# Attention and feed-forward block on 8 cores: scores and weighted values as plain float32 matmuls, q scales spread by DMA, inputs laid out by partition

## The chip, the cores and the metric

The kernel runs on the 8 cores of one Trainium2 chip. The cores don't talk to each other. The metric is the device time of the slowest core in microseconds; the median of 3 runs of the kernel before is 209.06 us (208.68 to 211.0).

## What is computed

The input is 4 sequences of 512 tokens of width 256, with 32 query heads, 4 key/value heads, head size 128, and a feed-forward part of width 1024:

```python
xn = layernorm(x)                                 # over the last axis
q, k, v = xn @ Wq, xn @ Wk, xn @ Wv               # 32, 4, 4 heads of 128
q, k = rope(rms_norm(q, q_norm_w)), rope(rms_norm(k, k_norm_w))
scores = causal(einsum("bhqd,bhkd->bhqk", q, repeat(k, 8)) * 128 ** -0.5)
attn = softmax(scores) @ repeat(v, 8)
g = gelu(qdot(xn, w_gating[0])) * qdot(xn, w_gating[1])   # e4m3 inputs
out = x + attn @ Wo + qdot(g, w_linear)
```

## The kernel before

Two cores share a sequence: each computes keys and values of all 512 tokens and takes 64 queries of each of the four 128-token blocks, 256 queries in all. It is written for each engine by hand: every engine has its own list of steps in program order, and semaphores tie the lists together. An engine that waits holds up everything behind it on its list.

**Units.** Heads are worked on in 16 pairs (`NP`); pair n is two heads that share one key/value head. Four heads make a quad; a quad's queries come in two units of 128 rows, so there are 16 units u (`NU`). q unit u goes: `q_proj(u)` on TensorE (PE), squares on ScalarE (ACT), `q_rotate` and `q_mean_square` on VectorE (DVE), `q_add` and `q_power` on GpSimd (POOL), `q_transposes` on PE, and a copy out of PSUM. A pair n has four query tiles i = 0 to 3, of 128 rows (64 queries of two heads) against (i + 1) x 128 keys. A tile goes: `scores` (PE), `masked_min` (DVE: scales the scores by `q_scale`, adds the mask, keeps the row minimum), `softmax_exp` (ACT), `inverse` (DVE), `normalise` (POOL), `transposes` (PE), copy out of PSUM, and then, for the pair, `weighted_values`, `oT_copy` and `out_proj`.

**Two-part numbers.** Scores and weighted values are taken in three fp32r passes: each operand is split in a high part (a copy by ACT in fp32r) and a low part (the rest, a subtraction by DVE: `kt_low`, `v_low`, `q_low`, `pT_low`), and `three_pass` (L321 to L324) adds high x high, high x low and low x high. The tiles of 128 keys (L433, L480) are plain float32. `out_proj` (L494) and all transposes are plain float32 too. `q_proj` is three passes before and after.

**q scales.** A unit has its rows by token, the scores have them by (head, query). So `q_mean_square` (L727) is four small DVE instructions of 64 partitions, each of which moves a quarter to other partitions while it adds epsilon; `q_power` (POOL, L1238) then writes `q_scale` at once.

**The main loop.** After a head (loads, LayerNorm, first keys, values, quads and pairs 0 and 1) body t, for t = 1 to 16, does the scores of pair t + 1, the transposes of pair t, the weighted values and output projection of pair t - 1, q projection of unit t + 5, and now and then a piece of the key or feed-forward work. Bodies 12 to 16 have another order (`late_body`).

**Loads.** All are issued by SyncE (SP) in one list. In the head the tables come as separate loads: identity, cosines and sines of keys and queries, the two norm weights (each one row broadcast to 128 partitions) and the mask. `norm_weights` (L656) on DVE waits for both norm weights, and stands ahead of `x_copy(1)` (L641) in DVE's list.

## Time and profile before

| | |
|---|---|
| median of 3 runs | 209.06 us (208.68 to 211.0) |
| span of the profiled execution, its own time from the first to the last instruction of the slowest core (core 5) | 207.4 us |
| the other cores | 202.6 to 206.2 us |
| PE busy | 175.4 us (85%), 1013 matmuls |
| DVE busy | 176.4 us (85%), 487 instructions |
| ACT busy | 130.3 us (63%), 499 |
| POOL busy | 132.1 us (64%), 148 |
| chain that ended last | DVE 50%, PE 26%, issue 11%, DMA 6% |
| read from HBM | 14.02 MB |

Busy times of matmuls overlap one another, since the end of each is modelled; the distance from one matmul's start to the next tells what PE is taken up with. A plain float32 matmul that isn't a transpose stands in the trace as two MATMUL records. The chain is followed back from the last instruction to whatever released it. Rows are of core 5.

### The profile page before, as it was taken

To read this page: it belongs to the slowest core of one execution; us is meant where nothing else is said; L and a number is where in the kernel's file an instruction comes from. 1 tells how busy PE (TensorE), PEld (TensorE's weight loads), DVE (VectorE), ACT (ScalarE), POOL (GpSimd) and SP (SyncE) were. 2 spreads that over 40 slices of the span, in tenths; PEclk is the share of its full clock that TensorE was granted. 3 is DMA by queue.
4 is the path that set the end of the run, shared out by engine and by line. 5 is a ranking of instruction groups with operands and counts; after the bars stand their busy time and mean duration, and the time that the engine had idled before them with its cause. 6 is when DMAs were issued, how large, how long until landed. Compare 5 with 4: busy or idle time off the path is not lost.

```text
span 207.4 us, 3758 instructions; the slowest of 8 cores (202.6 to 207.4 us)
## 1 busy us (share of the span) xinstructions
PE 175.4 (85%) x1013; PEld 148.0 (71%) x1013; DVE 176.4 (85%) x487; ACT 130.3 (63%) x499; POOL 132.1 (64%) x148
## 2 busy tenths in 40 slices
PE   6435999984999979998988799988997779699993
PEld 2235888982887868887876688876987568569872
DVE  3407985779999999999999999998999998998562
ACT  2122866786787758686947396775878456457820
...
GB/s 141 166 128 229 295 222 116 101 0 3 2 101 2 2 104 135 67 3 101 155 51 3 152 0 51 31 127 25 26 95 9 0 0 32 71 5 0 0 0 51
DMA packets 11731, 14.51 MB, mean 70 GB/s; under 512 B 704, under 2 KB 8384, under 8 KB 11712
## 3 DMA queue, kind: packets, MB, share of 16 engines
...
q8 instruction: 8, 0.13, 0.3%
...
HBM read 14.02 MB, written 0.26 MB: 69 GB/s over the span
## 4 chain that ended last, share of the span: by engine, by line
DVE 50%; PE 26%; issue 11%; DMA 6%; ACT 4%; SPq 2%; DVEq 1%; ACTq 0%
DVE probs L755 9%; DVE q_meansq L727 8%; PE bank_y L494 6%; DVE pT_lo L778 6%; DMA norm_w<-in_k_w 6%; DVE wg L795 5%; DVE rope_a L660 4%; DVE rope_b L663 3%; DVE wf_pow L785 3%; PE bank_t L457 2%; DVE q_lo L738 2%; PE bank_o L324 1%; PE bank_o L323 1%; PE bank_o L322 1%; PE bank_q L322 1%
## 5 line engine op out<-in xcount | busy, mean ns | idle before, releaser
L1038 ACT ACTIVATE probs<-probs,exp_bias 128x512 f32<-128x512 f32 (+2 forms) x64 | 36.0, 565 | 27.7 <-DVE exp_bias L755 27.5
L1251 POOL TENSOR_SCALAR probs<-probs,inv_sum 128x512 f32<-128x512 f32 (+3 forms) x60 | 36.3, 612 | 25.3 <-DVE inv_sum L764 25.3
L755 DVE CUSTOM_DVE_ANT_0 probs<-bank_s,maskf,q_scale 128x512 f32<-128x512 f32 (+2 forms) x64 | 33.6, 539 | 5.2 <-PE bank_s L324 4.7
L457 PE MATMUL bank_t<-idf,probs 128*128 128x128 f32 x160 | 27.9, 281 | 10.0 <-POOL probs L1251 8.6
L494 PE MATMUL bank_y<-wo_sb,oT 128*128 128x256 f32 x128 | 32.2, 397 | 1.0 <-ACT oT L1065 1.0
L778 DVE TENSOR_TENSOR pT_lo<-bank_t,pT_hi 128x384 fp32r<-128x384 f32 (+1 forms) x64 | 28.5, 448 | 3.3 <-ACT pT_hi L1052 3.3
L457 PEld LDWEIGHTS bank_t<-idf,probs 128*128 128x128 f32 x160 | 19.4, 143 | 16.4 <-POOL probs L1251 12.2
L494 PEld LDWEIGHTS bank_y<-wo_sb,oT 128*128 128x128 f32 x128 | 24.5, 198 | 5.3 <-issue 1.9
L1244 POOL TENSOR_TENSOR rope_a<-rope_a,rope_b 128x512 f32<-128x512 f32 x16 | 20.6, 1288 | 9.3 <-DVE rope_b L663 9.3
L1052 ACT ACTIVATE pT_hi<-bank_t 128x384 fp32r<-128x384 f32 (+1 forms) x64 | 25.1, 417 | 1.1 <-PE bank_t L457 1.1
L1199 POOL TENSOR_TENSOR wq_lo<-wq_raw,wq_hi 128x512 fp32r<-128x512 f32 x16 | 20.5, 1286 | 6.0 <-ACT wq_hi L959 6.0
L322 PE MATMUL bank_s<-kt_hi,q_hi 128*128 128x512 f32 (+2 forms) x48 | 21.4, 445 | 1.7 <-DVE exp_bias L755 1.7
L727 DVE TENSOR_SCALAR q_meansq<-q_sumsq 64x2 f32<-64x2 f32 x64 | 21.7, 339 | 0.7
L1255 POOL TENSOR_TENSOR wf_raw<-wf_raw,wf_pow 128x512 f32<-128x512 f32 x12 | 16.4, 1363 | 4.7 <-DVE wf_pow L790 4.7
L322 PE MATMUL bank_o<-pT_hi,v_hi 128*128 128x512 f32 (+2 forms) x48 | 17.9, 373 | 0.0
L1238 POOL TENSOR_TENSOR q_scale<-q_meansq,neg_half 128x4 f32<-128x4 f32 x16 | 16.7, 1045 | 0.3 <-DVE q_meansq L727 0.3
L324 PE MATMUL bank_o<-pT_hi,v_lo 128*128 128x512 f32 (+2 forms) x48 | 16.8, 350 | 0.0
L323 PE MATMUL bank_o<-pT_lo,v_hi 128*128 128x512 f32 (+2 forms) x48 | 16.7, 348 | 0.0
L324 PE MATMUL bank_s<-kt_hi,q_lo 128*128 128x512 f32 (+2 forms) x48 | 16.6, 345 | 0.0
L323 PE MATMUL bank_s<-kt_lo,q_hi 128*128 128x512 f32 (+2 forms) x48 | 16.6, 345 | 0.0
L322 PE MATMUL bank_q<-wq_hi,xq_hi 128*128 128x512 f32 x28 | 12.9, 460 | 3.2 <-DVE rope_b L663 2.9
L1015 ACT ACTIVATE q_square<-bank_q 128x128 bf16<-128x128 f32 x56 | 14.5, 275 | 0.8 <-PE bank_q L324 0.8
...
## 6 DMA issues: line engine op xcount, KB each, us to landing
wq_raw<-in_wq SPq DMA_DIRECT2D x8, 512.0 KB, 3.8
wo_sb<-in_wo SPq DMA_DIRECT2D x8, 512.0 KB, 3.5
wf_raw<-in_w_gating SPq DMA_DIRECT2D x8, 256.0 KB, 7.4
wf_raw<-in_w_linear SPq DMA_DIRECT2D x4, 256.0 KB, 2.8
x_sb<-in_x SPq DMA_DIRECT2D x2, 256.0 KB, 3.1
wv_sb<-in_wv SPq DMA_DIRECT2D x1, 512.0 KB, 12.5
...
```

Source lines behind the costliest of these rows:

```text
L322: pe.matmul(bank_ap, a_hi, b_hi, start=first, stop=False)
L323: pe.matmul(bank_ap, a_hi, b_lo, start=False, stop=False)
L324: return pe.matmul(bank_ap, a_lo, b_hi, start=False, stop=last)
L457: mm = pe.transpose(bank_t[i % 2][:, to:to + P], probs[:, n % 2, first:first + P], idf[:])
L494: mm = pe.matmul(bank_y[:, c * C:(c + 1) * C], oT[:, n % 2, h, c * P:(c + 1) * P], wo_sb[:, k % 2, (2 * n + h) % WOC], start=(n == 0 and h ...
L727: i = dve.tensor_scalar(q_meansq[h * R0:(h + 1) * R0, u % 2, 2 * a:2 * a + 2], src, RMS_EPS * D, None, ALU.add)
L755: dve.tensor_tensor_reduce(probs[:, r, tri(i)], bank_s[i % 2][:, part_of_bank(i)], maskf[:, S - w:S], scale=q_scale[:, q % 3, i // 2, s:s ...
L778: dve.tensor_tensor(p_blocks(pT_lo, r, i, w), bank_t[i % 2][:, at:at + w * P].rearrange("p (j t) -> p j t", t=P), p_blocks(pT_hi, r, i, w) ...
L1038: act.activation(p, p, ACT.Exp, bias=exp_bias[:, n % 2, i:i + 1], scale=-1.0, accum_out=row_sum[:, n % 2, i:i + 1]).then_inc(exp_done[i], 1)
L1052: act.activation(p_blocks(pT_hi, r, i, w), bank_t[i % 2][:, at:at + w * P].rearrange("p (j t) -> p j t", t=P), ACT.Copy).then_inc(pT_hi_do ...
L1244: pool.tensor_tensor(rope_a[:, u % 2], rope_a[:, u % 2], rope_b[:, u % 2], ALU.add).then_inc(q_added, 1)
L1251: pool.tensor_scalar(p, p, inv_sum[:, n % 2, i:i + 1], 1.0, ALU.mult, ALU.mult).then_inc(probs_ready[i], 1)
```

## The change

- Scores and weighted values become one plain float32 matmul for each block of columns; keys, values, q and transposed probabilities are kept once, in float32, and all of `kt_low`, `v_low`, `q_low` and `pT_low` are gone from DVE.
- The transposes of a pair go in three groups (tile 3; tiles 2 and 0; tile 1) instead of four, each copied out by one ACT instruction (512, 512, 256 columns).
- `q_mean_square` is one DVE instruction over 128 partitions. `q_power` writes `q_rstd` by token, and `spread_scales(u)` on SP moves it to the rows of the scores with four DMAs of 64 x 2 numbers each. `masked_min` waits for those DMAs.
- The host lays every input out by partition. Identity, norm weights and key tables come in one load, query tables and mask in a second one. The mask is copied by a new DVE step, `mask_copy`, ahead of `x_copy(1)`.
- LayerNorm's statistics and power go by halves. Some steps of the head stand in another order: `x_copy(0)` of ACT ahead of the first `wq_copy`, and the key tables ahead of the first `wq_low` on POOL. `x_own` and `xq_low` take one instruction for a half instead of two.

```diff
+        kt = sb("kt", [P, KV, S])
+        v_sb = sb("v_sb", [P, NB, KV, D])
         rope_a = sb("rope_a", [P, 2, W4])
         rope_b = sb("rope_b", [P, 2, W4])
-        q0 = sb("q0", [P, 2, 4, R0])
-        q_hi = sb("q_hi", [P, 2, NB, 4, R0], F32R)
-        q_lo = sb("q_lo", [P, 2, NB, 4, R0], F32R)
+        qT = sb("qT", [P, 2, NB, 4, R0])
...
+        pT = sb("pT", [P, 2, 15, P])
...
+        q_rstd = sb("q_rstd", [P, NS, 4])
...
+            def spread_scales(u):
+                if not 0 <= u < NU:
+                    return
+                q, c, k = u // RT, u % RT, u % NS
+                sp.wait_ge(q_pow, u + 1)
+                if q >= 3:
+                    for i in (2 * c, 2 * c + 1):
+                        sp.wait_ge(min_done[i], 2 * (q - 2))
+                for h in range(2):
+                    for a in range(2):
+                        sp.dma_start(q_scale[h * R0:(h + 1) * R0, q % 3, c, 2 * a:2 * a + 2],
+                                     q_rstd[a * R0:(a + 1) * R0, k, 2 * h:2 * h + 2]).then_inc(q_scaled[k], 16)
...
+                sp.dma_start(x_sb[:, 2 * j:2 * j + 2], x[:, 2 * j:2 * j + 2]).then_inc(x_in[j], 16)
+            sp.dma_start(wk_sb[:, 0], wk[:, 0]).then_inc(wk_in[0], 16)
+            sp.dma_start(given[:, 0:7 * D], tables[:, 0:7 * D]).then_inc(tables_in[0], 16)
             load_wq(0)
-            load_tables(0, cos_k, sin_k, 0, NB)
-            for a, row in ((0, q_w), (1, k_w)):
-                sp.dma_start(norm_w[:, a], row.rearrange("(o d) -> o d", o=1).broadcast_to([P, D])).then_inc(norms_in, 16)
-            load_tables(1, cos_q, sin_q, NB, RT)
-            sp.dma_start(wv_sb[:], wv_rows).then_inc(wv_in, 16)
-            sp.dma_start(wk_sb[:, :, D:W4], wk_rows[:, :, D:W4]).then_inc(wk_in[1], 16)
+            sp.dma_start(given[:, 7 * D:10 * D], tables[:, 7 * D:10 * D]).then_inc(tables_in[1], 16)
+            sp.dma_start(wv_sb[:], wv).then_inc(wv_in, 16)
+            sp.dma_start(wk_sb[:, 1:KV], wk[:, 1:KV]).then_inc(wk_in[1], 16)
             load_wq(1)
-            sp.dma_start(maskf[:, S - P:S], mask).then_inc(mask_in, 16)
-            for i in range(WFR):
+            for i in range(2):
...
                 load_wf(i)
+            load_wq(2)
+            spread_scales(0)
+            spread_scales(1)
             load_wo(0)
-            load_wq(2)
...
+            spread_scales(2)
+            spread_scales(3)
+            spread_scales(4)
             for t in range(-1, LAST):
+                if t >= 1:
+                    spread_scales(t + 4)
                 if t % 2 == 0 and 3 <= t // 2 + 4 < NQ:
...
             def scores(n, i):
-                if i == 0:
-                    mm = pe.matmul(bank[:, part_of_bank(0)], q0[:, q % 2, 2 * pair:2 * pair + 2].rearrange("p h r -> p (h r)"), kt0[:, g],
...
-                    mm = three_pass(bank[:, 0:w], a_hi, a_lo, kt_hi[:, g, 0:w], kt_lo[:, g, 0:w], True, True)
+                a = qT[:, q % 2, i, 2 * pair:2 * pair + 2].rearrange("p h r -> p (h r)")
+                mm = pe.matmul(bank[:, part_of_bank(i)], a, kt[:, g, 0:w], start=True, stop=True)
...
+                for i, keys in (((3, (0, 1, 2, 3)),), ((2, (2, 1, 0)), (0, (0,))), ((1, (1, 0)),))[kind]:
+                    pe.wait_ge(probs_ready[i], n + 1)
+                    for at, j in enumerate(keys):
+                        first, to = tri(i).start + j * P, (at + (1 if i == 2 else 0)) * P
+                        mm = pe.transpose(bank[:, to:to + P], probs[:, n % 2, first:first + P], idf)
+                mm.then_inc(pT_ready[kind], 1)
...
             def weighted_values(n):
-                for j in range(NB - 1):
-                    keys = slice(4 * j * P, (3 * j + 4) * P)
-                    three_pass(bank_o[:, j * P:NB * P], v_hi[:, j, g], v_lo[:, j, g], pT_hi[:, r, keys], pT_lo[:, r, keys],
-                               j == 0, False)
-                mm = pe.matmul(bank_o[:, (NB - 1) * P:NB * P], v3[:, g], pT_last[:, r], start=False, stop=True)
+                for j in range(NB):
+                    mm = pe.matmul(bank_o[:, j * P:NB * P], v_sb[:, j, g], p_keys(r, j), start=(j == 0), stop=(j == NB - 1))
...
+            def ln_moments(half):
+                dve.wait_ge(x_in[half], 16)
+                for j in (2 * half, 2 * half + 1):
                     i = dve.bn_stats(bn[:, j], x_sb[:, j])
-                i.then_inc(ln_chain, 1)
-            def ln_moments():
-                dve.wait_ge(ln_chain, 1)
-                for j in range(NB):
+                i.then_inc(ln_stats, 1)
+                dve.wait_ge(ln_stats, half + 1)
+                for j in (2 * half, 2 * half + 1):
                     i = dve.bn_aggr(mv[:, j], bn[:, j])
-                i.then_inc(ln_chain, 1)
...
             def norm_weights():
-                dve.wait_ge(norms_in, 32)
-                for made, given, factor in ((2, 1, -float(D) ** 0.5), (3, 1, float(D) ** 0.5), (4, 0, -1.0)):
-                    i = dve.tensor_scalar(norm_w[:, made], norm_w[:, given], factor, None, ALU.mult)
+                dve.wait_ge(tables_in[0], 16)
+                for made, a, factor in ((0, 1, -float(D) ** 0.5), (1, 1, float(D) ** 0.5), (2, 0, -1.0)):
+                    i = dve.tensor_scalar(norm_w[:, made], given_w[a], factor, None, ALU.mult)
                 i.then_inc(weights_made, 1)
...
-                for h in range(2):
-                    for a in range(2):
-                        src = q_sumsq[a * R0:(a + 1) * R0, u % 2].rearrange("p (j h) -> p j h", h=2)[:, :, h]
-                        i = dve.tensor_scalar(q_meansq[h * R0:(h + 1) * R0, u % 2, 2 * a:2 * a + 2], src, RMS_EPS * D, None, ALU.add)
-                i.then_inc(q_ms, 1)
-
+                dve.tensor_scalar(q_meansq[:, u % 2], q_sumsq[:, u % 2], RMS_EPS * D, None, ALU.add).then_inc(q_ms, 1)
+            def mask_copy():
+                dve.wait_ge(tables_in[1], 16)
+                dve.tensor_copy(maskf[:, S - P:S], mask_in_tables).then_inc(mask_made, 1)
...
                 dve.wait_ge(scores_ready[0 if i == 2 else i], n + 1)
-                dve.wait_ge(q_pow, RT * q + i // 2 + 1)
+                u = RT * q + i // 2
+                dve.wait_ge(q_scaled[u % NS], 64 * (u // NS + 1))
...
-            def pT_low(n, i):
-                if not 0 <= n < NP:
-                    return
-                dve.wait_ge(pT_hi_done[0 if i == 2 else i], n + 1)
-                r, w, at = n % 2, min(i + 1, NB - 1), part_of_bank(i).start
-                dve.tensor_tensor(p_blocks(pT_lo, r, i, w), bank_t[i % 2][:, at:at + w * P].rearrange("p (j t) -> p j t", t=P),
-                                  p_blocks(pT_hi, r, i, w).bitcast(F32), ALU.subtract).then_inc(pT_lo_done[i], 1)
...
+            ln_moments(0)
+            ln_moments(1)
             centre(0)
             centre(1)
             norm_weights()
+            mask_copy()
             x_copy(1)
             xq_low(0)
             xq_low(1)
...
             def body(t):
                 masked_min(t + 1, 3)
-                pT_low(t, 3)
                 masked_min(t + 1, 2)
                 q_rotate(t + 4)
-                q_low(t + 3)
-                pT_low(t, 2)
                 inverse(t + 1, slice(2, 4))
                 masked_min(t + 1, 1)
                 masked_min(t + 1, 0)
-                pT_low(t, 0)
                 if t in wf_at:
                     wf_exponent(wf_at[t])
...
             def pT_copy(n, kind):
+                blocks = 2 if kind == 2 else NB
+                src = bank_t[1 - kind % 2][:, 0:blocks * P].rearrange("p (j t) -> p j t", t=P)
+                act.activation(p_blocks(n % 2, kind), src, ACT.Copy).then_inc(pT_done[kind], 1)
...
+                if u >= NS:
+                    pool.wait_ge(q_scaled[u % NS], 64 * (u // NS))
+                pool.tensor_tensor(q_rstd[:, u % NS], q_meansq[:, u % 2], neg_half[:], ALU.pow).then_inc(q_pow, 1)
...
-            ln_power()
+            ln_power(0)
+            ln_power(1)
+            rope_tables(norm_w[:, 0], norm_w[:, 1], ck, sk, key_cos, key_sin, NB)
             wq_low(0, 0)
             wq_low(0, 1)
-            rope_tables(2, 3, ck, sk, 0, NB)
-            rope_tables(0, 4, cq, sq, NB, RT)
+            rope_tables(given_w[0], norm_w[:, 2], cq, sq, query_cos, query_sin, RT)
...
```

On DVE, body 2 of the main loop (`pT_lo`, `q_lo`: low parts; `exp_bias` rows: the row minimum of `masked_min`; `wf_pow`: rounding of feed-forward weights) reads before:

```order
L660 TENSOR_TENSOR rope_a<-bank_q,cq 128x512
L663 TENSOR_TENSOR rope_b<-bank_q,sq 128x4x64 x2
L738 TENSOR_TENSOR q_lo<-bank_m,q_hi 128x256 x2
L778 TENSOR_TENSOR pT_lo<-bank_t,pT_hi 128x3x128
L764 RECIPROCAL inv_sum<-row_sum 128x2
L755 ISA probs,exp_bias<-bank_s,maskf,q_scale 128x256
L755 ISA exp_bias 128x1
L755 ISA probs,exp_bias<-bank_s,maskf,q_scale 128x128
L755 ISA exp_bias 128x1
L778 TENSOR_TENSOR pT_lo<-bank_t,pT_hi 128x128
L785 TENSOR_SCALAR wf_pow<-wf_raw 128x512
```

and with the change:

```order
L658 TENSOR_TENSOR rope_a<-bank_q,cq 128x512
L661 TENSOR_TENSOR rope_b<-bank_q,sq 128x4x64 x2
L743 RECIPROCAL inv_sum<-row_sum 128x2
L734 ISA probs,exp_bias<-bank_s,maskf,q_scale 128x256
L734 ISA exp_bias 128x1
L734 ISA probs,exp_bias<-bank_s,maskf,q_scale 128x128
L734 ISA exp_bias 128x1
L755 TENSOR_SCALAR wf_pow<-wf_raw 128x512
```

The low parts are gone and nothing takes their place.

On PE, from a body's first scores to its weighted values (`bank_s`: scores, `bank_t`: transposes, `bank_o`: weighted values), before:

```order
L322 MATMUL bank_s<-kt_hi,q_hi 128x512
L323 MATMUL bank_s<-kt_lo,q_hi 128x512
L324 MATMUL bank_s<-kt_hi,q_lo 128x512
L457 MATMUL bank_t<-idf,probs 128x128 x4
L322 MATMUL bank_s<-kt_hi,q_hi 128x384
L323 MATMUL bank_s<-kt_lo,q_hi 128x384
L324 MATMUL bank_s<-kt_hi,q_lo 128x384
L433 MATMUL bank_s<-kt,q 128x128
L457 MATMUL bank_t<-idf,probs 128x128 x4
L410 MATMUL bank_m<-idf,rope_a 128x128 x4
L322 MATMUL bank_o<-pT_hi,v_hi 128x512
```

and with the change:

```order
L445 MATMUL bank_s<-kt,qT 128x512
L471 MATMUL bank_t<-given,probs 128x128 x4
L445 MATMUL bank_s<-kt,qT 128x384
L445 MATMUL bank_s<-kt,qT 128x128
L471 MATMUL bank_t<-given,probs 128x128 x4
L424 MATMUL bank_m<-given,rope_a 128x128 x4
L487 MATMUL bank_o<-pT,v_sb 128x512
L487 MATMUL bank_o<-pT,v_sb 128x384
L487 MATMUL bank_o<-pT,v_sb 128x256
L487 MATMUL bank_o<-pT,v_sb 128x128
```

Three matmuls become one, in the same place.

On SP, in the head, with the change (`q_scale<-q_rstd`: the spreading DMAs, eight for two units):

```order
L262 DMA wq_raw<-in_wq 128x1024
L292 DMA q_scale<-q_rstd 64x2 x8
L268 DMA wo_sb<-in_wo 128x1024
L274 DMA wf_raw<-in_wf 128x512 x2
L278 DMA y_sb<-in_x 64x2x256 x2
L268 DMA wo_sb<-in_wo 128x1024
L262 DMA wq_raw<-in_wq 128x1024
L292 DMA q_scale<-q_rstd 64x2 x12
```

Loads that stand behind a spreading step now wait for `q_power` of that unit.

## Rows read from the trace of the kernel before

**Rows 1.** Stretches of 20 us: busy us (instructions) by engine, TensorE clock, DMA share

```profile
0.00:20.00 20.00, 10.03 (x39) 6.26 (x40) 7.61 (x24) 4.17 (x9) 6.57 (x11) 0.79 0.66 162
80.00:100.00 20.00, 18.80 (x114) 16.30 (x113) 19.79 (x59) 15.36 (x61) 14.91 (x18) 1.00 0.24 80
```

The engines stand in the order PE, PEld, DVE, ACT, POOL.

**Rows 2.** Chain that ended last, shares by engine

```profile
DVE 50%; PE 26%; issue 11%; DMA 6%; ACT 4%; SPq 2%; DVEq 1%; ACTq 0%
```

**Rows 3.** Timeline of PE, first scores of bodies 1 and 14

```profile
54.08 0.63 PE L322 MATMUL bank_s<-kt_hi,q_hi 128*128 128x512 f32 x1
...
185.73 0.63 PE L322 MATMUL bank_s<-kt_hi,q_hi 128*128 128x512 f32 x1
```

Columns: start us, us, engine and line, operation and tiles, count.

**Rows 4.** Groups of DVE by line and shape: busy us, mean ns, idle before

```profile
L727 DVE TENSOR_SCALAR q_meansq<-q_sumsq 64x2 f32<-64x2 f32 x64 | 21.7, 339 | 0.7
L778 DVE TENSOR_TENSOR pT_lo<-bank_t,pT_hi 128x384 fp32r<-128x384 f32 x32 | 17.6, 549 | 2.4 <-ACT pT_hi L1052 2.4
L778 DVE TENSOR_TENSOR pT_lo<-bank_t,pT_hi 128x256 fp32r<-128x256 f32 x16 | 6.6, 410 | 0.9 <-ACT pT_hi L1052 0.9
L778 DVE TENSOR_TENSOR pT_lo<-bank_t,pT_hi 128x128 fp32r<-128x128 f32 x16 | 4.5, 284 | 0.0
L738 DVE TENSOR_TENSOR q_lo<-bank_m,q_hi 128x256 fp32r<-128x256 f32 x24 | 9.3, 414 | 1.0 <-ACT q_hi L1030 0.9
L669 DVE TENSOR_SCALAR k_meansq<-k_sumsq 128x4 f32<-128x4 f32 x4 | 0.9, 226 | 0.1
```

**Rows 5.** Timeline of PE in body 6, at full clock

```profile
100.40 0.40 PE L322 MATMUL bank_q<-wq_hi,xq_hi 128*128 128x512 f32 x1
100.63 0.39 PE L323 MATMUL bank_q<-wq_lo,xq_hi 128*128 128x512 f32 x1
...
101.09 1.89 PE L494 MATMUL bank_y<-wo_sb,oT 128*128 128x256 f32 x8
...
103.51 0.60 PE L457 MATMUL bank_t<-idf,probs 128*128 128x128 f32 x4
...
104.12 0.34 PE L323 MATMUL bank_s<-kt_lo,q_hi 128*128 128x384 f32 x1
104.30 0.35 PE L324 MATMUL bank_s<-kt_hi,q_lo 128*128 128x384 f32 x1
```

**Rows 6.** Timeline of the head: loads, norm weights, second half of x, first q projection

```profile
2.68 0.47 SPq L260 DMA_DIRECT2D wq_raw<-in_wq  x1
...
4.64 0.99 SPq L293 DMA_DIRECT2D norm_w<-in_k_w  x1
...
9.76 1.15 ACT L959 ACTIVATE wq_hi<-wq_raw 128x512 fp32r<-128x512 f32 x2 [7.75 <-DMA wq_raw<-in_wq]
...
16.49 0.50 DVE L656 TENSOR_SCALAR norm_w<-norm_w 128x128 f32<-128x128 f32 x3 [7.91 <-DMA norm_w<-in_k_w]
...
19.37 0.77 PE L322 MATMUL bank_q<-wq_hi,xq_hi 128*128 128x512 f32 x1
```

**Rows 7.** Timeline of POOL, DVE and PE: first scales, first scores, a wait

```profile
26.52 1.27 POOL L1199 TENSOR_TENSOR wq_lo<-wq_raw,wq_hi 128x512 fp32r<-128x512 f32 x1 [0.32 <-ACT wq_hi L959]
...
28.98 1.99 POOL L1238 TENSOR_TENSOR q_scale<-q_meansq,neg_half 128x4 f32<-128x4 f32 x2
...
33.69 0.75 DVE L755 CUSTOM_DVE_ANT_0 probs<-bank_s,maskf,q_scale 128x512 f32<-128x512 f32 x1 [0.93 <-PE bank_s L324]
...
52.00 0.47 PE L322 MATMUL bank_q<-wq_hi,xq_hi 128*128 128x512 f32 x1 [2.61 <-DVE rope_b L663]
```

**Rows 8.** DMA issues: KB each, median us from issue to landing

```profile
wq_raw<-in_wq SPq DMA_DIRECT2D x8, 512.0 KB, 3.8
...
out_x<-y_sb SPq DMA_DIRECT2D x1, 256.0 KB, 2.2
...
maskf<-in_mask SPq DMA_DIRECT2D x1, 64.0 KB, 9.9
```

396 lines of the change are left out of this document (157 added, 239 removed).

## The prediction, written before the change was run

> **What bounds the kernel now.** I read the stretches of 20 us first. In the middle of the kernel DVE is busy 19.79 of 20 us at a TensorE clock of 1.00, ACT 15.36 and POOL 14.91 [rows 1]; PE shows 18.80, but its busy times overlap. The chain of waits agrees: half of the span stands on DVE and a quarter on PE [rows 2]. So from body 1 on DVE sets the pace, and PE is next. Then I took the main loop's marks: body 1 starts at 54.1 us and body 14 at 185.7 [rows 3]. That makes three stretches: a head of 54.1, bodies 1 to 13 with 131.6 (10.1 each), and a tail of 21.7 to the end of the span.
>
> Next, what PE is really taken up with, from the distance between starts at full clock [rows 5]: an fp32r pass of 512 columns 0.23, of 384 columns 0.18, of 256 by the same rate 0.12; a plain float32 matmul of 256 columns is two records, eight of which take 1.89 with 0.38 for the last, so (1.89 - 0.38) / 7 = 0.216 for each, 0.43 for the matmul or 1.69 ns a column; a transpose (0.60 - 0.27) / 3 = 0.109.
>
> **What the change takes from DVE.** Gone are pT_low, 17.6 + 6.6 + 4.5 = 28.7, and q_low, 9.3. q_mean_square, 64 x 339 ns = 21.7, becomes 16 instructions on 128 x 4, for which the row of k_meansq has 226 ns: 3.6 [rows 4]. The low parts of keys and values, eight instructions at the 549 ns of a pT_low of 384 columns or a little more, make 4.5 more. In all 60 us of DVE's 176. In a body it is 28.7/16 + 9.3/16 + 18.1/16 = 3.5 us, which leaves DVE about 6.4 of 9.9. DVE is no longer the bound.
>
> **What it gives to PE.** A pair's scores have 512 + 384 + 256 + 128 = 1280 columns. Before: 3 x (0.23 + 0.18 + 0.12) + 0.22 for the plain 128 = 1.81 us. After: 1280 x 1.69 ns = 2.16. The weighted values have the same columns, so a pair costs PE 0.7 us more. That a float32 matmul of 512 columns goes at the rate of one of 256 is an extrapolation: if it cost no more than a 512-column matmul that is bound by something fixed, it could only be cheaper, and at the cheapest (the three-pass price) the 0.7 is 0.
>
> **Bodies 1 to 13.** PE's packed work in a body is then 2 x 2.16 for scores and weighted values, 14 transposes at 0.109 = 1.5, six q passes at 0.23 = 1.4, eight records of the output projection at 0.216 = 1.7: 8.95. Thirteen bodies: 116.4, plus ten key or feed-forward pieces of about 0.44 (4.4), minus q projection in bodies 11 to 13 and one set of q transposes (4.6): 116. Before it was 116 - 13 x 0.7 = 107 of 131.6: PE spent some 25 us waiting, mostly for what DVE had not yet done. With the change no other engine needs as much for a body as PE: DVE 6.4, POOL 14.91/20 x 9.9 = 7.4, ACT 7.6 and less, since its copies are fewer [rows 1]. But PE takes its list in order and each pair's work goes round through DVE, ACT and POOL, so I keep a quarter of the waiting, 6 us. Result: 122 against 131.6, **9.6 us less**. The ends: all waiting gone, 116; none gone and PE's extra work on top, 141.
>
> **The head.** norm_weights stands on DVE behind the norm weights' load, issued at 4.64, which ends DVE's idling only at 16.49, and x_copy(1) behind it [rows 6]. With the change norm_weights waits for the first table load and mask_copy for the second. Ahead of the end of that one are 1.79 MB (x 0.51, keys' weights 0.13, tables 0.45, quad 0 0.52, tables 0.19). At the 162 GB/s of the first 20 us [rows 1] they take 11 us, so x_copy(1) goes at about 12.3 and not at 17, 4.7 earlier. Of it 1 us is lost: the second wq_copy (1.15 us for two) now comes after x_own(1), and the wq_low behind it costs 1.27 [rows 6, 7]. So the first q projection starts at 15.7 instead of 19.4, **3.7 us less**. Bounds: 0, if the large load of tables is as late as the small ones were, and 6, if loads with longer rows run faster.
>
> From there the order is much the same, and DVE sheds 20 of its instructions: PE's work up to body 1 is 17.3 us from the first scores on, and the wait of 2.61 before q_proj(5) [rows 7] stays, as it stands on masked_min(1, 1) and the rotation behind it. Before, that stretch took 21.6; I take 18.4, **3.2 us less**.
>
> **The q scales by DMA.** In the head the two q_power end at 30.97 [rows 7]. SP then has up to four issues of 0.47 [rows 6] behind those of unit 0, and the last lands later. No row shows a copy within the chip's own memory. The nearest are the store of the output, 2.2 us, and the mask's load, issued behind bulk loads, 9.9 [rows 8]. I take 2.2, since at that time the queue has drained: it is the row with nothing ahead of it. Then tile 3 of pair 0, which needs unit 1, has its scales at 30.97 + 1.9 + 0.9 + 2.2 = 36.0 on the old clock of the head, where masked_min started at 33.69: 2.3 us late. PE isn't held: behind the first three scores it has 2.8 us of q projections, and only scores(0, 1) waits for that tile. With 9.9 us, masked_min is 10 late and some 5 us of it reach the end. In the main loop unit t + 4 is spread in body t and used in body t + 3, so its latency is hidden by two bodies, some 18 us; if the bodies shrank it still would be. The Trainium skill, "DMA: Bandwidth & Descriptors", on where the ~2 us goes, has a fixed cost of about 2.0 us a DMA; by it masked_min would be 2.1 late instead of 2.3, and the sum the same. No row of this trace shows a copy of that kind.
>
> SP's list: the load of a quad in an even body now stands behind the spread of that body, so it is issued near the body's end, not two bodies earlier. It takes 3.8 us [rows 8] and is needed by ACT some 7 us later: hidden, with about 2 us to spare after SP's own 1.9. Fewer and larger ACT copies, LayerNorm by halves and x_own in one instruction I put at nothing: the first is covered by PE's list, the others lie ahead of the load that ends the wait in the head.
>
> **The tail.** After body 14's start 21.7 us. PE gets 4 x 0.35 = 1.4 more, DVE has two pairs of pT_low (3.6) less and wasn't full there. I take 21.3.
>
> **Sum.** 54.1 - 3.7 - 3.2 = 47.2; 122; 21.3: a span of 190.5 against 207.4. The profiled execution lies 1.7 us below the median of the runs (209.06), which I keep: **192 us**.
>
> **Rivals.**
> 1. *PE's list can't be packed.* The pace stays where it was because the loop POOL normalise - PE transposes - ACT copy - exp - inverse is as long as a body. For it: POOL's probabilities wait for DVE all along; POOL needs 7.4 us a body with wf_add and the power in front of a normalise. Against it: the loop loses four pT_low and the three small instructions. Bodies stay at 131.6 less 2 or 3: span 190.5 + 7.5 = 198, time 200. Chance 0.2.
> 2. *More goes than I take.* Loads with longer rows give 2 us more in the head, PE waits for nothing in the loop (6 us): 192 - 8 = 184. Chance 0.08.
> 3. *SP's list is late.* If spreading holds the quads' loads back for 3 us beyond their slack in three bodies and the first scales land after 9.9: 192 + 9 + 5 = 206. It is against the measured 3.8 us and idle queues in the main loop (DMA share 0.24). Chance 0.05. Here too belongs that the change doesn't do what it says, with DVE's saved time returned as waits for scales: about the same 206.
> 4. *PE's clock falls, and the kernel is slower.* PE becomes the bound and its work is float32 without pause. The clock stood at 1.00 with PE at 18.80 of 20 and at 0.79 in the first 20 us, where for two fifths of the time it is at 1.2 GHz and not 2.4 [rows 1]. If denser work left PE at a mean of 0.81 over the kernel, 116 of packed work would be 143, and with 6 of waiting bodies 1 to 13 take 149, the head and the tail 4 more: 192 + 27 + 4 = 223; the point from which it decides is a mean of about 0.89, where some 145 us of packed work in the whole kernel grow by the 17 us gained. That the clock is 1.00 in the densest stretch of before speaks against it. Chance 0.06. The Trainium skill, "TensorE: Matmul & The Clock Gate", Part 1, says that a die whose third core starts dense matmuls is held to 13/16 of the clock; all eight cores do so here. The trace of before doesn't agree in its dense stretch, at 1.00.
>
> **Numbers.** Forecast 0.61, rivals 0.2, 0.08, 0.05, 0.06. The 8-in-10 range runs from rival 2 to a little beyond rival 1, with bounds of the head and the first scales: **183 to 204**. About 1% is what a measurement of this kernel can tell from no change. Faster by more: the forecast and rivals 1 and 2, with most of rival 3: 0.9. Within 1%: 0.04. Slower: 0.06.
>
> **What would show it.** Right: DVE falls to about 116 us busy and the chain's main share goes from DVE to PE; L656's answer starts near 9 us and the first q projection near 16; bodies come every 9.4 us, PE's starts are packed at 0.43 us for each record of 512 columns, and its clock stays at 1.00 in the middle. Wrong: PE waits of more than 1 us a body for POOL's probabilities (rival 1), ACT waiting for wq_raw in the loop or DVE for q_scale (rival 3), a granted clock under 0.95 (rival 4), or records of 512 columns well off 0.43.

## The result and the profile after

The changed kernel takes **217.5 us** (median of 4 runs, 213.9 to 218.8) against 209.1 for the kernel before on the same chip: a ratio of 1.029, with a 95% interval of 1.019 to 1.039. It is slower; the forecast was 192, the range 183 to 204. Medians are of all executions, while ratios leave out those over 1.5% above the fastest of the same kernel and those in which the cores of one die show a lower clock and a longer time, so the ratio of after stands on 213.9 and 216.5 (mean 215.2) and not on 218.6 and 218.8, and its profile is of the 216.5.

Its profile has a span of 214.6 us on the slowest core, where before had 207.4. By the marks of [rows 3], head, bodies 1 to 13 and tail take 55.6, 136.2 and 22.8 us; before they took 54.1, 131.6 and 21.7, and the forecast was 47.2, 122 and 21.3. All three missed, the loop by most. These are stretches of the slowest core of one execution each; the loop is much the same on all eight cores (133.4 to 136.4 in after, 129.5 to 131.6 in before), the head is not (49.2 to 55.6 and 49.9 to 54.1).

The page of the kernel after, its engines' busy times and its chain of waits (answering [rows 2]):

```profile
PE 184.9 (86%) x917; PEld 138.0 (64%) x917; DVE 125.0 (58%) x343; ACT 127.2 (59%) x439; POOL 133.1 (62%) x149
...
DMA 24%; POOL 22%; SPq 16%; PE 13%; DVE 9%; issue 7%; ACT 7%; DVEq 0%; POOLq 0%; ACTq 0%
SPq L292 13%; DMA wf_raw<-in_wf 13%; POOL wf_raw L1186 7%; DMA wq_raw<-in_wq 6%; DMA given<-in_tables 5%; POOL q_rstd L1169 5%; POOL probs L1182 3%; PE bank_o L487 3%; PE bank_y L501 3%; DVE wf_pow L755 3%; DVE wf_pow L760 2%; ACT probs L976 2%; POOL rope_a L1175 1%; PE bank_s L445 1%; POOL wq_lo L1131 1%
```

DVE did lose 51 of its 176 us. But the chain did not pass to PE, which has 13% of it. Most is DMA, POOL and SPq (SyncE's issues), three that hardly showed in [rows 2]. By line the chain is headed by SP's L292, the spreading of the q scales, and by the loads of the feed-forward pieces, with 13% each. The waits of the whole kernel after (engine, what waited, for what: us in total, times, longest) say who stood still for them:

```profile
POOL wf_raw L1186 <- DVE wf_pow L760: 21.7, 10, 4.2
...
DVE wf_pow L755 <- DMA wf_raw<-in_wf: 18.7, 8, 4.1
...
ACT wq_hi L903 <- DMA wq_raw<-in_wq: 11.7, 6, 3.2
...
DVE probs L734 <- DMA q_scale<-q_rstd: 10.1, 1, 10.1
```

The second row is the one to look at: DVE's rounding of a feed-forward piece waits for the piece's load eight times, and there are exactly eight pieces loaded in the main loop. Stretches of 20 us (columns as in [rows 1]):

```profile
80.00:100.00 20.00, 20.00 (x103) 15.42 (x102) 14.01 (x37) 14.73 (x53) 17.10 (x20) 1.00 0.21 54
120.00:140.00 20.00, 17.25 (x86) 12.90 (x84) 10.64 (x30) 12.55 (x47) 12.39 (x14) 1.00 0.26 81
```

Between 80 and 100 us, before the first of those loads, the kernel is what the forecast said: PE without a gap, 103 matmul records. Between 120 and 140 every engine does less, at the same granted clock, so the clock isn't what holds them there. Distances between the starts of bodies 1 to 14, in us:

| kernel | bodies 1 to 13 |
|---|---|
| before | 10.0 9.7 10.7 8.9 9.4 9.9 11.3 8.8 11.4 9.1 9.5 11.6 11.5 |
| after | 10.4 8.9 10.0 9.0 9.0 13.0 9.6 11.1 12.5 9.9 10.0 13.0 9.9 |

Bodies 1 to 5 of after take 47.3, 9.5 each (forecast 9.4 for all); bodies 6 to 13 take 88.9, 11.1 each. The chain of waits says why. From the trace of after, the chain that ended last, from 118 to 131 us (start, us, what; the short gaps left out):

```profile
117.96 0.44 POOL probs L1182
118.40 0.99 POOL q_rstd L1169
...
119.41 0.47 SPq L292
...
119.92 0.60 SPq L292
...
120.56 0.60 SPq L292
...
121.58 0.46 SPq L292
...
122.10 0.57 SPq L262
...
122.72 4.01 DMA wf_raw<-in_wf
...
126.75 0.44 DVE wf_pow L755
...
127.21 0.44 DVE wf_pow L760
...
127.72 1.64 POOL wf_raw L1186
...
129.55 0.38 POOL probs L1182
129.93 0.99 POOL q_rstd L1169
```

It is a ring. POOL's power makes a unit's q scales (q_rstd). SP waits for it, issues the four spreading DMAs, in an even body a quad's load, and only then the load of the next feed-forward piece, since its list is taken in order. The piece lands 4.0 us later, DVE makes the two steps of its rounding, POOL adds (wf_add, 1.64), and behind that addition in POOL's own list stand a normalise and the next q_power. One turn is one body: piece t is added in body t + 1, ahead of the power of unit t + 5, behind whose spreading load t + 1 stands. It takes 129.93 - 118.40 = 11.5 us here, longer than PE's body of 9.0: 10.6 in the eleven steps from 118.40 up to 129.93 that are shown, the rest in gaps. The eight loads are issued between 99.98 and 177.87, one every 11.13 us (11.0 to 11.4 on all eight cores; 9.04 in before).

### The profile page after: what moved, and what is told of

It is laid out like the page before. It is cut to its first block, busy times and chain, and to the rows that moved or that the text cites. A ratio compares the mean times of both kernels' runs of the same rounds, so it can differ in the third digit from the quotient of the medians.

```text
span 214.6 us, 3378 instructions; the slowest of 8 cores (206.2 to 214.6 us)
## 1 busy us (share of the span) xinstructions
PE 184.9 (86%) x917; PEld 138.0 (64%) x917; DVE 125.0 (58%) x343; ACT 127.2 (59%) x439; POOL 133.1 (62%) x149
## 4 chain that ended last, share of the span: by engine, by line
DMA 24%; POOL 22%; SPq 16%; PE 13%; DVE 9%; issue 7%; ACT 7%; DVEq 0%; POOLq 0%; ACTq 0%
SPq L292 13%; DMA wf_raw<-in_wf 13%; POOL wf_raw L1186 7%; DMA wq_raw<-in_wq 6%; DMA given<-in_tables 5%; POOL q_rstd L1169 5%; POOL probs L1182 3%; PE bank_o L487 3%; PE bank_y L501 3%; DVE wf_pow L755 3%; DVE wf_pow L760 2%; ACT probs L976 2%; POOL rope_a L1175 1%; PE bank_s L445 1%; POOL wq_lo L1131 1%
## 5 line engine op out<-in xcount | busy, mean ns | idle before, releaser
L976 ACT ACTIVATE probs<-probs,exp_bias 128x512 f32<-128x512 f32 (+2 forms) x64 | 35.9, 563 | 19.7 <-DVE exp_bias L734 19.6
L445 PE MATMUL bank_s<-kt,qT 128*128 128x512 f32 (+3 forms) x128 | 43.5, 439 | 2.1 <-DVE exp_bias L734 2.1
L1182 POOL TENSOR_SCALAR probs<-probs,inv_sum 128x512 f32<-128x512 f32 (+3 forms) x60 | 35.5, 599 | 11.6 <-DVE inv_sum L743 11.4
L487 PE MATMUL bank_o<-pT,v_sb 128*128 128x512 f32 (+3 forms) x128 | 39.9, 457 | 0.0
L471 PE MATMUL bank_t<-given,probs 128*128 128x128 f32 x160 | 27.2, 277 | 12.9 <-POOL probs L1182 10.8
L471 PEld LDWEIGHTS bank_t<-given,probs 128*128 128x128 f32 x160 | 20.3, 142 | 25.1 <-POOL probs L1182 12.1
L988 ACT ACTIVATE pT<-bank_t 128x512 f32<-128x512 f32 (+1 forms) x48 | 25.5, 531 | 15.6 <-PE bank_t L471 15.6
L487 PEld LDWEIGHTS bank_o<-pT,v_sb 128*128 128x128 f32 x128 | 24.5, 201 | 14.1 <-issue 9.2
L1186 POOL TENSOR_TENSOR wf_raw<-wf_raw,wf_pow 128x512 f32<-128x512 f32 x12 | 18.7, 1559 | 21.7 <-DVE wf_pow L760 21.7
L445 PEld LDWEIGHTS bank_s<-kt,qT 128*128 128x128 f32 x128 | 21.8, 195 | 7.5 <-issue 3.2
L903 ACT ACTIVATE wq_hi<-wq_raw 128x512 fp32r<-128x512 f32 x16 | 10.0, 624 | 11.7 <-DMA wq_raw<-in_wq 11.7
L1169 POOL TENSOR_TENSOR q_rstd<-q_meansq,neg_half 128x4 f32<-128x4 f32 x16 | 16.6, 1042 | 0.0
L1000 ACT ACTIVATE oT<-bank_o 128x256 f32<-128x256 f32 x32 | 10.6, 386 | 9.8 <-PE bank_o L487 9.8
```

What stands on the lines that cost most here:

```text
L445: mm = pe.matmul(bank[:, part_of_bank(i)], a, kt[:, g, 0:w], start=True, stop=True)
L471: mm = pe.transpose(bank[:, to:to + P], probs[:, n % 2, first:first + P], idf)
L487: mm = pe.matmul(bank_o[:, j * P:NB * P], v_sb[:, j, g], p_keys(r, j), start=(j == 0), stop=(j == NB - 1))
L976: act.activation(p, p, ACT.Exp, bias=exp_bias[:, n % 2, i:i + 1], scale=-1.0, accum_out=row_sum[:, n % 2, i:i + 1]).then_inc(exp_done[i], 1)
L988: act.activation(p_blocks(n % 2, kind), src, ACT.Copy).then_inc(pT_done[kind], 1)
L1169: pool.tensor_tensor(q_rstd[:, u % NS], q_meansq[:, u % 2], neg_half[:], ALU.pow).then_inc(q_pow, 1)
```

## The experiments

Theory A, held from here on: the loss is that ring, and the edge that closes it is the place of load_wf behind spread_scales in SP's loop. Its rivals: A2, the quads' loads (ACT waits 11.7 us for them), which stand behind the same issues; B, the slowdown lies in plain float32 on PE or in the layout; C, the small DMAs cost by themselves, wherever they stand. "Loads first" means that SP's loop issues its loads ahead of the spreading. All medians and times are us; the three columns are the stretches of the profiled execution.

| kernel | median | ratio to before [95%] | head | bodies 1-13 | tail |
|---|---|---|---|---|---|
| after | 217.5 | 1.029 [1.019, 1.039] | 55.6 | 136.2 | 22.8 |
| e1 after, loads first in the loop | 200.8 | 0.959 [0.953, 0.966] | 54.0 | 122.0 | 23.0 |
| e2 after without spreading | 198.7 | 0.949 [0.942, 0.957] | 49.2 | 124.6 | 22.8 |
| e3 before + spreading | 218.8 | 1.045 [1.037, 1.053] | 56.2 | 138.9 | 22.3 |
| e4 e1, and loads first in the head | 198.5 | 0.947 [0.939, 0.954] | 51.5 | 122.0 | 22.8 |
| e5 after, only the pieces' loads first | 200.9 | 0.960 [0.955, 0.965] | 54.0 | 122.1 | 22.8 |
| e6 before + layout and LayerNorm by halves | 207.2 | 0.986 [0.982, 0.990] | 52.6 | 131.3 | 21.7 |
| e7 e2 with a head in another order | 197.2 | 0.943 [0.937, 0.949] | 47.5 | 124.5 | 22.8 |
| e8 e4 with e7's head, first scales as before | 194.7 | 0.937 [0.922, 0.952] | 47.2 | 122.0 | 23.3 |
| e10 e3, loads first everywhere | 202.5 | 0.968 [0.963, 0.973] | 52.4 | 125.1 | 22.0 |
| e11 after, spreading issued twice | 237.6 | 1.135 [1.124, 1.146] | 55.2 | 158.2 | 22.8 |

**e1: the loads ahead of the spreading, in the loop alone.** Nothing is removed; the same DMAs are issued in another order.

```diff
             for t in range(-1, LAST):
-                if t >= 1:
-                    spread_scales(t + 4)
                 if t % 2 == 0 and 3 <= t // 2 + 4 < NQ:
                     load_wq(t // 2 + 4)
                 if WFR <= t < NWF:
                     load_wf(t)
                 if t % 2 == 1 and 2 <= (t + 1) // 2 < NWO:
                     load_wo((t + 1) // 2)
+                if t >= 1:
+                    spread_scales(t + 4)
```

> The changed kernel with one edit: in the main loop SP issues the loads of an iteration (quad, feed-forward weights, output weights) ahead of the spreading of the q scales, not behind it. Theory A (loop through SP's list): the load of feed-forward piece t stands behind four spreading DMAs that wait for q_power(t + 4), and q_power stands on POOL behind the normalise and the wf_add that need piece t - 1, so that a body can't be shorter than power 1.0 + four issues 2.4 + load 3.3 + exponent and magic 0.9 + wf_add 1.6 + hops, about 10.4 us. With the edit bodies 4 to 12 fall to the 9.0 of bodies 2, 4 and 5 of the changed kernel or a little more: 9 x 1.3 = 12 us less, 204 to 208 us; the wait of wf_pow for wf_raw (18.7 us) goes. Theory B (PE's float32 work is the price): PE's packed work is the same, the time stays at 215 to 218. Theory C (the many small DMAs slow the large ones): their number is the same, loads still take 3.7 us and the time stays within 2 us of 217.

Measured: 200.8, and 122.0 for bodies 1 to 13, which take 8.8 to 10.2 each. From e1's page the chain, and the stretch that was thin in after:

```profile
PE 49%; POOL 16%; DMA 9%; DVE 7%; ACT 6%; issue 6%; SPq 5%; DVEq 0%; ACTq 0%; POOLq 0%
```

```profile
120.00:140.00 20.00, 20.00 (x103) 14.84 (x102) 13.10 (x36) 13.62 (x47) 16.17 (x19) 1.00 0.21 62
```

The 103 records that after has between 80 and 100 us are now here too, and half of the chain is PE. The order of SP's list costs 14.2 us of the loop, 13.9 of it in bodies 6 to 13, and the eight loads are now issued every 9.39 us. That is more than the 12 us expected, and the time lies below the 204 to 208. B and C would have left it near 217, so neither is the price of the loop. The edit doesn't remove the ring: load t + 1 now stands behind the spreading of unit t + 4 and no longer t + 5, so that one turn spans two bodies, some 18 us, and has time to spare.

**e2: after without the spreading**, the q scales made as before by 64 small DVE instructions:

```diff
-                dve.tensor_scalar(q_meansq[:, u % 2], q_sumsq[:, u % 2], RMS_EPS * D, None, ALU.add).then_inc(q_ms, 1)
+                for h in range(2):
+                    for a in range(2):
+                        src = q_sumsq[a * R0:(a + 1) * R0, u % 2].rearrange("p (j h) -> p j h", h=2)[:, :, h]
+                        i = dve.tensor_scalar(q_meansq[h * R0:(h + 1) * R0, u % 2, 2 * a:2 * a + 2], src, RMS_EPS * D, None, ALU.add)
+                i.then_inc(q_ms, 1)
```

> The changed kernel with only the spreading undone: q_mean_square is again four small DVE instructions, q_power writes q_scale itself, no DMA for scales; float32 matmuls, inputs by partition and LayerNorm by halves stay. Theory A: both prices of the SP list go, the loop (as with the loads first, about 12 us) and the head, where masked_min of pair 0 waited 10.1 us for its scales and the quad 3 load stood behind the spreading: 196 to 202 us, near my forecast for the whole change, and DVE busy rises by 18 us without harm. Theory B: 213 us or more, since PE keeps its 11 us more. Theory C: the same as A here; it differs from A in the run with the loads first.

Measured: 198.7, 16.5 below the 215.2 of after's ratio, with DVE busy 143.0 instead of 125.0. The loop takes 124.6. So the saved DVE time of spreading is worth 2.6 us there when the loads stand first (e1: 122.0). The head takes 49.2, 6.4 less than after's: of that more below.

**e3: the kernel before with the spreading alone.** Three-pass matmuls and old layout stay.

```diff
+            def spread_scales(u):
...
-                dve.wait_ge(q_pow, RT * q + i // 2 + 1)
+                dve.wait_ge(q_scaled[u % NS], 64 * (u // NS + 1))
...
             for t in range(-1, LAST):
+                if t >= 1:
+                    spread_scales(t + 4)
```

> The kernel before with only the spreading added: one DVE instruction for q_mean_square, four DMAs a unit on SP in the places the changed kernel has them; three-pass matmuls, inputs and LayerNorm as before. Theory A: the same loop comes up, now with DVE's low parts in it, so bodies 4 to 12 take 10.6 us or more, and the head is 2 to 5 us later; DVE's 18 us less can't be used: 212 to 222 us against 209. Theory B: without float32 on PE there is nothing that costs, and DVE, the bound, has 18 us less: 198 to 206. Theory C: 210 to 220, with loads that take longer than before's 3.8 us.

Measured: 218.8, 4.5% slower than before. The waits of e3 are those of after:

```profile
POOL wf_raw L1278 <- DVE wf_pow L814: 19.3, 10, 3.8
...
DVE wf_pow L809 <- DMA wf_raw<-in_w_gating: 11.5, 4, 3.8
```

B falls here too: neither plain float32 nor the layout is needed for the loss. DVE was the bound of before and is relieved here (157.7 us busy, before 176.4), and the kernel still lost.

**e4: loads first in the head as well** (pieces 2 and 3, wo 0 and 1 and the residual ahead of the first spreading; quad 3 stays behind it).

```diff
             load_wq(2)
-            spread_scales(0)
-            spread_scales(1)
-            load_wo(0)
             load_wf(2)
             load_wf(3)
+            load_wo(0)
             load_own()
             load_wo(1)
+            spread_scales(0)
+            spread_scales(1)
             load_wq(3)
```

> The run with the loop's loads first, and in the head too the loads that need no unit's scales (output weights 0 and 1, feed-forward pieces 2 and 3, own rows of x) issued ahead of the first spreading; quad 3 stays behind it. Theory A: SP is idle from 19 to 29.7 us in the head, so these go out there; quad 3's load no longer queues behind 2.3 MB (it took 8.8 us and ACT waited 3.2 for it): 2 to 4 us less than with the loop alone, 201 to 205. Theory B: no change, 215 to 218.

Measured: 198.5, a head of 51.5 and the same loop. Head loads behind the spreading cost 2.5 us. What is left of the spreading's price in the head, 51.5 against e2's 49.2, is met by the 2.6 us that it gives in the loop: e4 and e2 are equal.

**e5: only the pieces' loads first**, the quads' loads still behind the spreading.

```diff
             for t in range(-1, LAST):
+                if WFR <= t < NWF:
+                    load_wf(t)
                 if t >= 1:
                     spread_scales(t + 4)
                 if t % 2 == 0 and 3 <= t // 2 + 4 < NQ:
                     load_wq(t // 2 + 4)
-                if WFR <= t < NWF:
-                    load_wf(t)
```

> The changed kernel with only the load of the feed-forward piece ahead of the spreading in the main loop; the quads' and output weights' loads stay behind it. Theory A (the loop goes through the feed-forward load): nearly all of what moving all three loads gave (217.5 to 200.8), so 200.5 to 203. Rival A2 (the quads' loads, for which ACT waited 11.7 us in the changed kernel, are the price): 209 or more, since they stay where they were.

Measured: 200.9, the same as e1. The wait for the quads' loads is still there in e5's trace:

```profile
ACT wq_hi L903 <- DMA wq_raw<-in_wq: 10.5, 5, 3.6
```

10.5 us of waiting that cost nothing, since ACT isn't the bound. A2 falls: the quads' loads are late, at no price.

**e6: the kernel before with the layout and LayerNorm by halves alone.** It takes from the change the inputs by partition, the two loads of tables and ln_moments(half), and leaves all matmuls and scales as before:

```diff
-            load_tables(0, cos_k, sin_k, 0, NB)
-            for a, row in ((0, q_w), (1, k_w)):
-                sp.dma_start(norm_w[:, a], row.rearrange("(o d) -> o d", o=1).broadcast_to([P, D])).then_inc(norms_in, 16)
-            load_tables(1, cos_q, sin_q, NB, RT)
+            sp.dma_start(given[:, 7 * D:10 * D], tables[:, 7 * D:10 * D]).then_inc(tables_in[1], 16)
```

> The kernel before with only the third part of the change: all inputs by partition in fewer loads, tables in two loads, LayerNorm by halves, mask_copy, the moved steps of the head; three-pass matmuls and the four-instruction q_mean_square stay (three small tiles share room that is free at that time, since the tables are kept). My forecast put 3.7 us on this part. Theory A: 0.5 to 3 us less than before, 206 to 208.5, with the first scores at 30 to 32. Rival (the float32 part gives nothing and this part gives all that the run without spreading has): 200 or less.

Measured: 207.2, 1.4% faster (the interval ends at 0.990, so under 2%), all in the head (52.6 against 54.1). The loop is the old one, 131.3. A first form of this kernel, without the three shared tiles, didn't fit in the core's memory and has no time.

**e7: e2 with a head in another order.** The identity is a load of its own, the tables stand behind quad 0, norm_weights and mask_copy behind x_copy(1) and xq_low(1) on DVE, the first wq_copy behind x_own(1) on ACT, and the key tables behind quad 0's low parts on POOL.

```diff
+            sp.dma_start(given[:, 0:D], tables[:, 0:D]).then_inc(ident_in, 16)
             sp.dma_start(wk_sb[:, 0], wk[:, 0]).then_inc(wk_in[0], 16)
-            sp.dma_start(given[:, 0:7 * D], tables[:, 0:7 * D]).then_inc(tables_in[0], 16)
             load_wq(0)
+            sp.dma_start(given[:, D:7 * D], tables[:, D:7 * D]).then_inc(tables_in[0], 16)
...
             centre(1)
-            norm_weights()
-            mask_copy()
             x_copy(1)
...
             xq_low(1)
+            norm_weights()
+            mask_copy()
```

> The run without spreading, with the head's waits for tables taken away: identity in a load of its own behind x, quad 0 ahead of the other tables, x_copy(1) and xq_low ahead of norm_weights and mask_copy on DVE, quad 0's low parts ahead of the key tables on POOL. If the tables' late landing (8.3 and 11.3 us) holds the head, the first scores come 2.5 to 4.5 us earlier and the time is 194 to 196.5 against 198.7. Rival: quad 0 or the values' weights hold it instead, and less than 1 us is won.

Measured: 197.2, a head of 47.5, 1.7 less than e2's. The expected 2.5 to 4.5 us (194 to 196.5) missed: 1.5 us were won in all, so only a part of the tables' wait lay on the way to the first scores.

**e10: e3 with the loads first, in head and loop** (e4's order on the kernel before).

> The kernel before with the spreading of the scales and with SP's loads ahead of it, in the main loop and the head (as in the run with all loads first). Theory A: without the loop DVE's 18 us less count, as DVE is the bound of the kernel before: 1.1 us a body, bodies 1 to 13 at 117 to 122 instead of 131.6, 198 to 204 us. If spreading costs something that isn't SP's order (small DMAs, their latency): 209 or more. Theory B has the same as A here.

Measured: 202.5, 3.2% faster than before. It differs from e3 by the order of one engine's list, and that is 16.3 us. It also shows that relieving DVE alone, with the old matmuls, is a gain: a loop of 125.1 against 131.6, though not the expected 117 to 122.

**e8: the pieces together.** e4 with e7's head, and the scales of units 0 to 3 made as before, since these are what the head waits for. The edit's core:

```diff
+                if u < 4:
+                    dve.wait_ge(q_pow, u + 1)
+                else:
+                    dve.wait_ge(q_scaled[(u - 4) % NS], 64 * ((u - 4) // NS + 1))
```

> The best of what the runs show: units 0 to 3 get their scales as in the kernel before (no DMA in the head), units 4 to 15 by spreading with SP's loads ahead, and the head edits of the run without spreading. Its head should take 47.5 us as there, bodies 1 to 13 122.0 as with the loads first, the tail 22.8: a span of 192.3 and 194 to 195.5 us.

Here cores 4 to 7 had a mean granted clock of 0.924 to 0.941 and took 199.7 to 202.1 us, cores 0 to 3 0.989 to 0.997 and 190.5 to 192.7, so no ratio is taken. The same kernel again:

> The same kernel as in the run e8_mixed_head, of which no comparison with the kernel before was had. On its undisturbed die the cores took 190.5 to 192.7 us. Expected: a span of about 192.5 and 194 to 195.5 us, a ratio of 0.93.

Measured: 194.7 (194.4 to 195.1), 6.3% faster than before and the shortest time of all, though its interval overlaps that of e7: head 47.2, loop 122.0. The chain from its page and a stretch of its trace:

```profile
PE 56%; POOL 16%; DVE 10%; issue 5%; ACT 5%; DMA 4%; SPq 1%; DVEq 0%; ACTq 0%; POOLq 0%
```

```profile
80.00:100.00 20.00, 20.00 (x99) 15.06 (x98) 14.69 (x41) 15.65 (x60) 16.79 (x19) 1.00 0.32 80
```

**e11: a dose of the suspected cost.** After, with the spreading of units 5 to 15 issued twice, the second time into a tile that nobody reads: four more issues in each turn of the ring, and as many small DMAs.

```diff
             def spread_scales(u):
+                spread_once(u, q_scale)
+                if u >= 5:
+                    spread_once(u, q_again)
```

> The changed kernel (spreading ahead of the loads) with the four spreading DMAs of units 5 to 15 issued twice, the second time into a tile that nobody reads. If the loop through SP's list holds the bodies (A), each of bodies 3 to 12 gets four more issues of 0.6 us, 2.4 us: 9 or 10 bodies, 22 us more, 235 to 242 us. If the loop isn't it, 217 to 221.

Measured: 237.6, and 158.2 for the loop (155.6 to 158.6 on all eight cores, where after has 133.4 to 136.4). Its trace, the chain of waits over one turn of the ring:

```profile
112.61 0.47 SPq L301
...
116.96 0.60 SPq L301
...
117.61 3.05 DMA wf_raw<-in_wf
...
120.68 0.44 DVE wf_pow L764
...
121.14 0.44 DVE wf_pow L769
...
121.66 1.63 POOL wf_raw L1195
...
123.48 0.44 POOL probs L1191
123.92 0.99 POOL q_rstd L1178
```

Eight issues stand on the chain where four did. The loads of the pieces are issued from 103.63 to 198.15, one every 13.50 us instead of 11.13: 2.4 more, which is four issues of 0.60. From the first of the eight loads to the last that makes 16.6 of the loop's 22 us; the other 5.4 lie before and behind them.

**e12: the same dose with the loads first** (e4 with the second spreading), to tell the price of small DMAs as such.

> The run with all loads first, with the same doubling of the spreading of units 5 to 15. A: SP's issues stand behind the loads and nothing waits for them but scores two bodies later: within 1.5 us of 198.5. If small DMAs as such slow the kernel (theory C): 201 or more, and the loads' times to landing grow.

Measured: 206.6. Cores 4 to 7 had a mean granted clock of 0.907 to 0.925 in the profiled execution and took 201.7 to 204.3 us, so no ratio is taken. Its other four cores are these:

```profile
core 0: 194.8 us, clock 0.980
core 1: 193.3 us, clock 0.979
core 2: 197.2 us, clock 0.965
core 3: 193.7 us, clock 0.982
```

All eight of e4's are between 193.3 and 196.3. Bodies 1 to 13 take 122.0 to 122.1 on each of these four cores, as on all eight of e4's, where the same dose cost after 22 us. So C falls for the loop, as far as four cores can tell; a small price in the head or the tail is not excluded.

## Why the prediction was wrong

**The step that failed is "SP's list".** It looked at one load that the new issues are moved ahead of, the quad's, found it hidden, and stopped. For that load no price was right, though not because it is hidden with 2 us to spare: ACT waits for it five times in e5, up to 3.6 us, and the time is e1's. The same iteration of SP's loop issues the feed-forward piece, which stands behind the spreading as well, and it isn't priced anywhere in the prediction. In the kernel before SP's list waited for nothing but free buffers. In the changed kernel SP waits for q_power, POOL's q_power stands in its list behind wf_add of the piece before, and wf_add needs the piece that SP has not issued. The wait added is the last edge of a ring, and a ring longer than a body has no slack to be hidden in: its length is the pace. That ring could have been read from the code, which the diff shows, and a sum of its parts set against the 8.95 of a body. It is worth 14.2 us in the loop (e1), and e11 shows it by a dose.

**Rival 3 named the place and not the mechanism.** It had SP's list late for the quads' loads, in three bodies by 3 us each: 206, chance 0.05. It is eight pieces, each turn 11.1 us where 9.4 were forecast, and the time was 217.5.

**The rest of the loop came out, in part by luck.** With loads first, e1 has 122.0 where 122 was forecast. The sum was 116 of packed work and 6 of waiting; in e1's loop PE is busy 118.2 and idle 3.9, so two misses of 2 us cancel. In the timeline of after, a tile's scores of 512 columns and what follows them are

```profile
102.82 1.02 PE L445 MATMUL bank_s<-kt,qT 128*128 128x512 f32 x2
103.68 0.60 PE L471 MATMUL bank_t<-given,probs 128*128 128x128 f32 x4
```

Two records in 103.68 - 102.82 = 0.86 us, 0.43 each as forecast; over packed stretches bodies take 9.0, the 8.95 of the working. Rival 1 (PE's list can't be packed, a loop of some 129) is refuted by e1's 122.0. Rival 2 (184) is out of reach even of e8. Rival 4 (a lower clock) is not the cause: PE's densest stretches, in after, e1 and e8, have a granted clock of 1.00, 2.4 GHz. Its sign came all the same, a mean of 0.941 on after's slowest core, but before's has 0.948. In after's loop the clock falls to 0.50, 1.2 GHz, between 107.6 and 110.8 us and between 175.9 and 179.1; just ahead of these PE was busy only 5.48 of 7.5 and 4.46 of 7.8 us, so the standing still came first.

By the rule cited from the Trainium skill, "TensorE: Matmul & The Clock Gate", Part 1, such a die would be held to 13/16, 0.81. The trace of e4 doesn't agree: its cores have a mean of 0.971 to 0.991 over the whole kernel, all eight at work. Traces of e12 and of the first run of e8 agree in part: on cores 4 to 7, and on no others, there are stretches at 0.81 (on core 6 of e12 from 104 to 118 us, PE busy 14.00 of 14) between others at 1.00 (120 to 130 us, 10.00 of 10), and bodies 1 to 13 take 127.9 to 129.3 us there and not 122.0. What decides between the two isn't shown. So rival 4's mechanism exists, at a smaller price than its 27 us in the loop, but it has no part in the 217.5.

**The head missed by 8.4 us, and in three ways.** A caution first: that is the slowest core's head, and in one execution the heads of the eight cores lie up to 6.3 us apart. Their means are 52.2 in before, 50.7 in e6, 47.8 in e2, 49.7 in e4, 51.4 in e1 and 51.7 in after. By the means the change gave 0.5 us in the head and not 6.9.
- *The tables.* 3.7 us were forecast for layout and LayerNorm; alone they give 1.5 (e6). The first q projection was forecast for 15.7 and starts at 16.2 to 16.7 in e1, e2, e5 and e6, near enough. But it was set against the 19.37 of before's slowest core; the others of the same execution have it from 15.5 to 19.7, with a mean of 17.6, and e3 and e10, whose head is the same up to there, have means of 17.6 and 17.5. So half of the 3.7 was chance of one core. In after the mean is 16.6, and on its slowest core the tables came late in their turn. From its timeline (in brackets the wait and what ended it):

```profile
10.40 0.50 DVE L654 TENSOR_SCALAR norm_w<-given 128x128 f32<-128x128 f32 x3 [1.80 <-DMA given<-in_tables]
...
14.41 1.26 DVE L718 COPY maskf<-given 128x128 f32<-128x128 f32 x1 [3.52 <-DMA given<-in_tables]
...
18.69 0.77 PE L336 MATMUL bank_q<-wq_hi,xq_hi 128*128 128x512 f32 x1 [0.29 <-issue]
```

  L654 starts at 10.40 where the forecast said near 9; e1, e2 and e5 have 8.2 to 9.0. L718, the mask's copy, stands ahead of x_copy(1) and waits for the second load of tables, so the first projection starts at 18.69.
- *The relief of DVE.* 3.2 forecast; e2, with float32 and the layout, has 49.2 against e6's 52.6: 3.4, and 2.9 by the means. This term was about right.
- *The spreading in the head.* The forecast had masked_min 2.3 late at 36.0, at no cost. It started at 36.08, but that is luck, since the first scores were off too: it comes 4.5 us behind them (31.61), where before it came 1.2 behind, so 3.3 late. And the price was also in another place:

```profile
29.76 5.00 SPq L292 DMA_DIRECT2D q_scale<-q_rstd  x8
...
38.50 0.56 SPq L262 DMA_DIRECT2D wq_raw<-in_wq  x1
```

  Eight issues keep SP for 5.0 us, 0.63 from one start to the next and not the 0.47 that was taken. Quad 3 is issued at 38.50, where before it was at 32.24. After's head is 6.4 us longer than e2's, 3.9 by the means. 1.6 of it (0.3 by the means) lies between after and e1, whose heads are the same program: that is chance, the late tables of after's slowest core. 2.5 (1.7) are the head loads put behind the spreading (e1 against e4), and 2.3 (1.9) are what is left of the spreading itself (e4 against e2), for which DVE's masked_min still waits 10.0 us in e4.

**DVE** came to 125.0 us busy and not 116. Nearly all of the 9 is one term: q_mean_square on 128 x 4 was put at the 226 ns of k_meansq, and took 781:

```profile
L714 DVE TENSOR_SCALAR q_meansq<-q_sumsq 128x4 f32<-128x4 f32 x16 | 12.4, 781 | 0.0
```

That is 12.4 us instead of 3.6 (answering [rows 4]). The mean hides two kinds. On the slowest core nine of the sixteen take 1224 to 1240 ns, and each of them runs beside POOL's addition for a feed-forward piece, as here:

```profile
127.72 1.64 POOL L1186 TENSOR_TENSOR wf_raw<-wf_raw,wf_pow 128x512 f32<-128x512 f32 x1 [3.98 <-DVE wf_pow L760]
...
128.16 1.23 DVE L714 TENSOR_SCALAR q_meansq<-q_sumsq 128x4 f32<-128x4 f32 x1
```

The first ends at 129.36, the second at 129.39. So it is on all eight cores: all 72 instructions of over 1 us end 0.02 to 0.03 us behind such an addition, and 46 of the other 56 take 149 to 161 ns. The small instruction lasts until POOL's ends, so the mean of a row from another place in the program can't price it. It changed little of the time, as DVE is no longer the bound (16 to 18 us of DVE are worth 2.6 in the loop, e2 against e1). **The tail** is 22.8 (22.8 to 23.3 in every kernel with plain float32, 21.7 to 22.3 in those without), forecast 21.3: 1.1 more than before of PE's extra 1.4, so that DVE's relief, for which 1.8 were taken off, gave 0.3 at most.

The landing of a spreading DMA was put at 2.2 us, and by a sentence on the Trainium skill, "DMA: Bandwidth & Descriptors", at about 2.0. The row has 1.8, so the trace agrees roughly with both, though the page's fit is of DMAs that GpSimd issues, and SP issues these:

```profile
q_scale<-q_rstd SPq DMA_DIRECT2D x64, 0.5 KB, 1.8
```
